# A Mamba and mixture-of-experts layer: the last chunk's softplus sum moves from GpSimd to TensorE and ScalarE

## The edit

TensorE adds `dt` and `soft` of the last chunk by two matmuls with the identity into work bank 0, one half of the channels in each of the steps 10 and 11 of the third chunk, and ScalarE copies the sum back to `dt`. The product `dtu` stays on GpSimd, and goes from behind the product of step 10 to behind that of step 11. The two turns of `dtu` and their copies move to steps 14 and 15.

```diff
-                ("t3a", 0), ("t3b", 0), ("y2a", 0), ...
+                ("s3a", 0), ("s3b", 0), ("t3a", 0), ("t3b", 0), ("y2a", 0), ...
@@ TensorE
+            def sum_dt_job(d):
+                q = NQ - 1
+                bank, made = job_bank(f"s{q}{'ab'[d]}")
+                pe.wait_ge(soft_ready, DT * (q + 1))
+                nc.tensor.matmul(psum[:, bank, :], ident[:, :], dt[:, q % 2, d, :], start=True, stop=False)
+                nc.tensor.matmul(psum[:, bank, :], ident[:, :], soft[:, d, :], start=False, stop=True).then_inc(made, 1)
...
-                if q == 2 and n in (12, 14):
-                    dtu_job(3, (n - 12) // 2)
+                if q == 2 and n in (10, 11):
+                    sum_dt_job(n - 10)
+                if q == 2 and n in (14, 15):
+                    dtu_job(3, n - 14)
@@ ScalarE
-                    if n <= 1:
+                    if n <= 1 and q < NQ - 1:
                         act.wait_ge(dt_ready, DT * q + d + 1)
+                    elif n <= 1:
+                        job_taken(f"s{q}{'ab'[d]}")
...
+            def finish_last_dt(d):
+                q = NQ - 1
+                rows, taken = job_made(f"s{q}{'ab'[d]}")
+                nc.scalar.activation(dt[:, q % 2, d, :], rows, ACT.Copy).then_inc(taken, 1)
...
-                if q == 2 and n in (13, 15):
-                    take_dtu(3, (n - 13) // 2)
+                if q == 2 and n in (10, 11):
+                    finish_last_dt(n - 10)
+                if q == 2 and n in (14, 15):
+                    take_dtu(3, n - 14)
@@ GpSimd, times_u
-                gp.wait_ge(dt_ready, DT * (q + 1))
+                if q < NQ - 1:
+                    gp.wait_ge(dt_ready, DT * (q + 1))
+                else:
+                    for d in "ab":
+                        bank, before = JOB[f"s{q}{d}"]
+                        gp.wait_ge(w_taken[bank], before + 1)
...
-                    elif n == (10 if q == 0 else 6 + q):
+                    elif q < 2 and n == (10, 7)[q]:
                         finish_dt(q + 1)
-                    elif n == (11 if q == 0 else 8 + q):
+                    elif n == (11, 9, 11)[q]:
                         times_u(q + 1)
```

More of the change, by code:

```diff
@@ L396, in layer_program @@
                 ("bc3", 1), ("dt3a", 0), ("dt3b", 1), ("y1a", 0), ("y1b", 1), ("t2a", 0), ("t2b", 1), ("out1a", 0), ("out1b", 1), ("rank1", 1),
-                ("t3a", 0), ("t3b", 0), ("y2a", 0), ("y2b", 1), ("out2a", 0), ("out2b", 1), ("z3a", 0), ("rank2", 1), ("z3b", 0),
+                ("s3a", 0), ("s3b", 0), ("t3a", 0), ("t3b", 0), ("y2a", 0), ("y2b", 1), ("out2a", 0), ("out2b", 1), ("z3a", 0), ("rank2", 1), ("z3b", 0),
                 ("out3a", 0), ("out3b", 1), ("rank3", 2)]
```

## The program it belongs to

```python
dt = jax.nn.softplus(x_conv @ W_dt + b_dt)
def step(h, ins):
    u_t, dt_t, B_t, C_t = ins
    dA = jnp.exp(dt_t[:, :, None] * A)
    h = dA * h + (dt_t * u_t)[:, :, None] * B_t[:, None, :]
    y_t = jnp.einsum('bdn,bn->bd', h, C_t)
    return (h, y_t)
_, ys = lax.scan(step, h0, xs)          # 16 states of 256 channels
...
probs = jax.nn.softmax(full, axis=-1)   # router: the two best of 8 experts
```

## The kernel as it stood

| what | value |
|---|---|
| three runs | 382.21, 383.79, 384.03 us; median 383.79 |
| profiled execution | 382.99 us, its span 381.2 us |
| busy over the span | TensorE 75%, VectorE 73%, ScalarE 57%, GpSimd 70% |
| 164 to 174 us | VectorE 9.09 of 10 us, GpSimd 9.56, ScalarE 7.51, TensorE 9.68 |
| 174 to 184 us | VectorE 8.93 of 10 us, GpSimd 9.05, ScalarE 7.65, TensorE 6.17 |
| 184 to 194 us | VectorE 8.18 of 10 us, GpSimd 9.07, ScalarE 7.34, TensorE 5.36 |
| TensorE's granted clock, the same three stretches | 0.81, 0.83, 0.88 of full speed |

### Profiler output for the unedited kernel

How to read it: one execution, slowest core, us unless ns; L and a number is a source line. 1 busy time by engine, 2 the same in 40 slices (tenths; PEclk the granted TensorE clock), 3 DMA queues, 4 the chain that set the end, 5 groups by cost and what they waited for, 6 DMA issues and landing times. The chain is left out here.

```text
span 381.2 us, 5253 instructions
## 1 busy us (share of the span) xinstructions
PE 286.5 (75%) x1594; PEld 207.8 (55%) x1594; DVE 278.3 (73%) x425; ACT 216.6 (57%) x437; POOL 266.0 (70%) x226
## 2 busy tenths in 40 slices
PE   8797899678877649696465999763389999998700
PEld 6445457446765345486353655332378888887600
DVE  2699889999999799999899899987021333335565
ACT  1858987969964794767757674644003333222305
POOL 4607689977898899999989996995700555556622
PEclk9999999999999987978985899998599999999955
DMA  7061078554343254223112321001153434232773
GB/s 215 24 224 57 2 225 282 156 182 141 102 156 138 83 167 149 70 71 111 56 64 70 131 69 58 0 15 43 51 147 90 121 116 123 82 87 90 217 211 111
DMA packets 35787, 42.91 MB, mean 113 GB/s; under 512 B 3862, under 2 KB 26331, under 8 KB 35760
## 3 DMA queue, kind: packets, MB, share of 16 engines
q1 hardware_dynamic: 32336, 37.38, 32.2%
q0 software_dynamic: 2304, 4.24, 3.4%
q10 hardware_dynamic: 1120, 0.97, 0.9%
HBM read 30.11 MB, written 12.79 MB: 113 GB/s over the span
## 5 line engine op out<-in xcount | busy, mean ns | idle before, releaser
L1443 POOL TENSOR_TENSOR product<-state,c_wide 128x1024 f32<-128x1024 f32 x64 | 149.8, 2346 | 35.3 <-DVE state L1685 23.8
L1078 ACT ACTIVATE psum<-dt,a_neg 128x512 f32<-128x512 f32 x88 | 59.1, 685 | 33.5 <-DVE state L1685 32.3
L682 PE MATMUL psum<-ident,product 128*128 128x128 f32 x384 | 54.7, 290 | 18.8 <-POOL product L1443 18.8
L1685 DVE TENSOR_TENSOR_SCAN state<-psum,drive 128x512 f32<-128x512 f32 x50 | 59.8, 1214 | 4.2 <-ACT psum L1078 3.9
L682 PEld LDWEIGHTS psum<-ident,product 128*128 128x128 f32 x384 | 46.2, 149 | 28.8 <-POOL product L1443 25.7
L1570 POOL DMA_INDIRECT result_rows<-state,result_at x30 | 30.3, 1010 | 40.6 <-DVE state L1899 33.3
L1656 DVE TENSOR_TENSOR drive<-dtu,psum 128x1024 f32<-128x1024 f32 x46 | 55.3, 1201 | 3.8 <-PE psum L649 3.8
L1685 DVE TENSOR_TENSOR_SCAN state<-psum,carry,drive 128x512 f32<-128x512 f32 x42 | 52.8, 1271 | 0.2
L1524 POOL DMA_INDIRECT slot_rows<-sent,scatter_at x32 | 32.8, 1026 | 10.3 <-issue 6.8
L916 PE MATMUL psum<-product,fc_sb 128*128 128x320 f32 x128 | 36.1, 435 | 1.1 <-DVE product L1867 1.1
L1344 ACT ACTIVATE u<-psum 128x640 f32<-128x640 f32 x16 | 11.3, 703 | 38.4 <-PE psum L916 38.4
(11 more groups left out here) (259 smaller groups left out, 556.1 us busy)
## 6 DMA issues: line engine op xcount, KB each, us to landing
c_wide<-c_rows SPq DMA_DIRECT2D x32, 512.0 KB, 4.2
slot_rows<-blank SPq DMA_DIRECT2D x8, 325.0 KB, 4.9
c_wide<-slot_rows SPq DMA_DIRECT2D x8, 325.0 KB, 3.9
result_rows<-zeros SPq DMA_DIRECT2D x8, 256.0 KB, 5.1
late_rows<-zeros SPq DMA_DIRECT2D x8, 256.0 KB, 4.4
fc_sb<-in_c_fc SPq DMA_DIRECT2D x8, 256.0 KB, 2.9
proj_sb<-in_c_proj SPq DMA_DIRECT2D x8, 256.0 KB, 2.7
c_wide<-result_rows SPq DMA_DIRECT2D x8, 256.0 KB, 5.8
```

Of the source, the lines that this page charges most:

```text
L682: last = nc.tensor.matmul(y_part(j, d), product[:, i, d, j * P:(j + 1) * P], ident[:, :], is_transpose=True, start=False, stop=True, skip_ ...
L1078: nc.scalar.activation(psum[:, A_BANK + d, :], dt[:, q % 2, d, :], ACT.Exp, scale=a_neg[:, n:n + 1]).then_inc(decay_ready, 1)
L1443: nc.gpsimd.tensor_tensor(product[:, U % PRODUCTS, channels, :], state[:, U % RING, channels, :], wide, ALU.mult).then_inc(product_ready, 1)
L1685: nc.vector.tensor_tensor_scan(state[:, U % RING, d, :], decay, rows, before, ALU.mult, ALU.add).then_inc(scanned, 1)
```

## Forecast, written ahead of the run

VectorE's state scans were taken to set the pace, with GpSimd's dt times u delaying the score chain and the reciprocal of denom. The shift was to reach the end: 383.8 + 2.3 = 386.1 us, range 384.2 to 387.6.

## On the chip

Run time went up by 0.8%.

The changed kernel takes 386.15 us (median of 7 runs, 385.26 to 387.12), the kernel before 382.73 us (7 runs on the same chip, 382.21 to 384.56). The ratio is 1.008, with a 95% interval of 1.0058 to 1.0102: 2.2 to 3.9 us slower. The profiled execution of the changed kernel took 387.11 us, its span 385.4 us.

A forecast was written before the change was run, and what follows sets the result against it.

The forecast's parts named there:

- The addition that GpSimd lost: Third chunk, GpSimd: removing the 2.35 us addition frees little, as the next product but one already waited 0.95 us for scans.
- The order: GpSimd, third chunk: step 11's product goes first, from about 182.2 to 184.5 us, dt times u after it; some 1.0 us.
- ScalarE's second copy: Third chunk: copy ends near 185.9 us, behind step 13's decays; dt times u ends near 188.3, score chain 2.4 us later.
- The matmuls and copies: Third chunk: TensorE's four additions fall into gaps; the first copy's 0.55 us on VectorE's step 12 wait vanishes in a longer wait.
- The delay: Last chunk: VectorE runs nearly full, so the shift reaches the end, 383.8 + 2.3 = 386.1 us.
- The prediction's rival: Last chunk takes back VectorE's waits of 1.03, 0.45 and 0.38 us: about 384.2 us; within 0.5% was given 0.30.
- The forecast of 386.1 us: Whole kernel: 383.8 + 2.3 us, range 384.2 to 387.6; slower by over 0.5% was given 0.62.

## Review

### Why the prediction was right, and which term was too small

The change makes the kernel slower because the product of `dt` and `u` on GpSimd now ends later than before, and the router's score chain stands right behind it in GpSimd's list: the score chain starts 2.7 us later, VectorE's wait for `denom` rises from 1.71 to 3.92 us, and the scans behind that wait start 2.7 us later. With the score chain put first, and all else of the change kept, the kernel took 383.27 us, 1.0005 of the kernel before (interval 0.9988 to 1.0023), where the change took 1.008 (1.0058 to 1.0102).

Point by point:

- *The addition that GpSimd lost was said to be worth little.* That held. GpSimd's waits ahead of the products of steps 9 and 10 are now 1.78 and 2.22 us, both for VectorE's scans, where they were 0 and 0.95 us: the 2.35 us became idle time.
- *The order was said to cost about a microsecond.* `dt` times `u` used to run while the scans of step 11 were still going; now GpSimd idles there and does it afterwards. With this order alone, and the addition still on GpSimd, the kernel took 384.66 us, 1.0029 of before, and the score chain started 1.01 us later.
- *`dt` times `u` was said to wait for ScalarE's second copy, done near 185.9 us, to start as soon as it is done and to delay the score chain by 2.4 us.* The wait is there, 1.60 us. The copy was done at 185.37 + 0.57 = 185.94 us, and GpSimd started at 186.46, 0.52 us after it. This is the term that was too small: the time from the end of ScalarE's copy to the start of the waiting GpSimd operation, taken as nothing, is 0.52 us. It recurs in the changed kernel with this copy moved up in ScalarE's list (done at 184.75, start at 185.27 us), which took 384.66 us, 1.0035 of before. Counted from the start of the scans of step 11, so that the drift of 0.23 us between the two profiles falls out, the forecast put the copy's end at 6.07, the end of `dt` times `u` near 8.48 and the reciprocal near 14.08 us, and they came at 5.89, 8.77 and 14.39 us. ScalarE was thus 0.18 us quicker than forecast, which hid a part of the 0.52, and the score chain came 2.7 us later instead of 2.4.
- *The matmuls and copies were said to cost nothing beyond that.* That held. Added to the kernel before, with GpSimd's list as it was, they left it at 382.94 us, 1.0006 of before (0.9989 to 1.0023). The first copy does put the decays of step 12 off (VectorE waits 1.36 us for them instead of 0.88), but that goes into the wait for `denom`, which was there already.
- *The delay was said to stay to the end.* That held: 2.69 us at step 15 stand beside 2.2 to 3.9 us by the ratio. The prediction's rival, that VectorE's waits of 1.03, 0.45 and 0.38 us in the last chunk would take the delay back, did not come: in the changed kernel's profile they are 2.06, 0.45 and 0.39 us.
- *The forecast of 386.1 us* lies beside the measured 386.15 partly by luck: it put 2.3 us on 383.79, the median of three runs known then, where the measured kernel before has 382.73 us and the loss is some 3.1 us (0.8%). Its own steps gave 2.4 us, too, and the sum took 2.3. What the 0.4 us between the delay of 2.7 and the loss of 3.1 us are is not shown; they lie within the interval.

The kernel takes the sum from PSUM to its reader on GpSimd by way of a copy on ScalarE, and that put ScalarE's list, and the 1.60 us of wait, between the two. The Trainium skill (Trainium Kernel Development and Optimization, Key Constraints) states that GpSimd cannot access PSUM; no run here tries it.

For operations of 128x1024 the traces show 2.35 us on GpSimd (the addition) against 1.20 us on VectorE (`dtu` times B, one operand in PSUM); the same addition on VectorE, made in the first chunk, takes 0.69 us for 128x512, half of that size. The Trainium skill (GPSIMD Engine Reference, the paragraphs ahead of its section 1) calls GpSimd the wrong choice for ordinary elementwise arithmetic, VectorE being roughly twice as fast. The trace agrees on the durations. Still the time of the addition on GpSimd was no gain to be had: no engine's wait in the kernel before ends with it.

### What to carry to other kernels

Before work is taken off a busy engine, look at what that engine does with the free time: if its next operations already wait for another engine, the time turns into waiting. Look next at what stands behind each moved operation in the engine's list, not only at who reads its result: here the product's own readers had time, and the short score chain behind it, with VectorE waiting at its end, had none. A result handed from one engine to another by way of a third arrives when that third engine's list comes to it, so the copy's place in the list belongs in the sum, and so does the time from its end to the reader's start (0.52 us here).

### What was not expected of the hardware

`dt` times `u` on GpSimd, where it had waited for ScalarE's copy, started 0.52 us after the copy had ended, in the changed kernel and in the one with the second copy moved up alike; a product on GpSimd that came after VectorE's scans started 0.13 us after them (in the kernel with nothing but the order changed the scans ended at 180.35 + 2.31 = 182.66, and the product came at 182.79 us). Why the first is longer was not tried; in the program `dt` times `u` has several waits in front of it in the list, the product fewer.

In the last chunk VectorE waits for a TensorE job that stands behind four matmuls of 128x512. They ran near a rise of the granted clock, which came at different places among them. The TensorE groups (count, then ns min/median/max, first and last start us) and VectorE's wait, of the kernel before:

```profile
L626 PE MATMUL psum<-u,diag_d x4: 592/692/1061, 210.8 to 212.7; 128*128 128x512 f32 x4
...
213.59 1.22 DVE L1656 TENSOR_TENSOR drive<-dtu,psum 128x1024 f32<-128x1024 f32 x1 [1.03 <-PE psum L649]
```

and of the changed kernel:

```profile
L626 PE MATMUL psum<-u,diag_d x4: 964/1061/1062, 213.8 to 216.3; 128*128 128x512 f32 x4
...
217.53 1.22 DVE L1680 TENSOR_TENSOR drive<-dtu,psum 128x1024 f32<-128x1024 f32 x1 [2.06 <-PE psum L649]
```

The granted clock was 0.50 of full speed from 203 to 212 us and 0.99 from 212 to 215 before; after the change it was 0.50 from 206 to 215 us and 0.66 from 215 to 218 (0.50 up to 217 us, 0.98 in the last one). VectorE waited 1.03 us there before and 2.06 us after, so the two profiled executions differ by more than the score chain explains. No run shows this as an effect of the change: in the profiles of the other kernels that have all the added work the wait was 0.90 us (second copy moved up), 1.74 us (score chain first) and 1.83 us (the added work alone). Whether the change shifts it on average, one profile of each kernel doesn't show. The Trainium skill (TensorE: Matmul & The Clock Gate, Part 1) has two levels of the clock, 1.2 and 2.4 GHz. The trace agrees: 0.50 and 0.99 of full speed are these two, and the same matmul took at most 1,061 ns and at least 592 ns.
